# Transposed x, a new joint order of the engines, zero-padded operands, and bf16 halves of x and the queries by GpSimd

## The diff under test

- The host also hands over x transposed (`xT`). The self-attention chunks load it, and TensorE no longer transposes them. The cross-attention chunks are transposed as before.
- From the second chunk on, ScalarE copies the queries (and the transposed x of cross chunks) to SBUF in fp32 (`q_f`, `xT_f`), and GpSimd makes the two halves (`split_q`, `split_x`). ScalarE and VectorE made them before.
- The maxima of a chunk are laid out so that one transpose of 128 columns takes the place of four.
- Operands that used 3 or 64 of 128 rows (the biases, the last tile of the down projection) are padded with zeros to 128, and the matmul with the block-diagonal `vx_blk` becomes four with 32 columns.
- The written order of all five engines is new, in the loop and behind it, as are the numbers of maxima per part.

The core of the diff; the reordering is shown for one part of TensorE's loop and for GpSimd's loop:

```diff
-        bias3 = sb("bias3", [3, 2, HID], BF16)
-        ones3 = sb("ones3", [3, P], BF16)
+        bias3 = sb("bias3", [P, 2, HID], BF16)
+        ones3 = sb("ones3", [P, P], BF16)
...
+        xT_in = xtok.rearrange("p t n -> p (t n)").rearrange("p (k n) -> p k n", k=KT)
...
+        xT_f = sb("xT_f", [P, KT, CHUNK])
...
+        q_f = sb("q_f", [P, KT, CHUNK])
...
+                if not is_cross(s):
+                    sp.dma_start(xT_in[:, :, :], t["xT"][s].rearrange("(k p) n -> p k n", p=P)).then_inc(A.x_in.sem, 16)
+                    return
...
-                for tt in range(TILES):
-                    last = nc.tensor.transpose(bank_of(use).bitcast(BF16)[0:4 * PAIRS, tt * P:(tt + 1) * P],
-                                               nm_tok[s % 2][:, tt, :, :, :].rearrange("p j h g -> p (j h g)"),
-                                               identb[:, :])
-                last.then_inc(fill_of(use), 1)
+                nc.tensor.transpose(bank_of(use).bitcast(BF16)[:, 0:P],
+                                    nm_tok[s % 2][:, :, :, :, :].rearrange("p j h g t -> p (j h g t)"),
+                                    identb[:, :]).then_inc(fill_of(use), 1)
...
-                    nc.tensor.matmul(ps_o[:, :], vx_blk[par][:, grp, :], pr[1][:, 2, :],
-                                     start=False, stop=True, skip_group_check=True).then_inc(A.o_ps.sem, 1)
+                    for h in range(4):
+                        head = slice(32 * h, 32 * h + 32)
+                        last = nc.tensor.matmul(ps_o[head, :], vx_blk[par][:, grp, head], pr[1][:, 2, :],
+                                                start=False, stop=True, skip_group_check=True)
+                    last.then_inc(A.o_ps.sem, 1)
...
-                tiles = [(a, P if a < FFT - 1 else FFR) for a in range(FFT)]
-                split_matmul(ps_y[:, 0:HID], [(hT_hi[0:r, a, :], hT_lo[0:r, a, :]) for a, r in tiles],
-                             [(wdT[0][0:r, a, :], wdT[1][0:r, a, :]) for a, r in tiles],
+                split_matmul(ps_y[:, 0:HID], [(hT_hi[:, a, :], hT_lo[:, a, :]) for a in range(FFT)],
+                             [(wdT[0][:, a, :], wdT[1][:, a, :]) for a in range(FFT)],
...
+                    nc.tensor.matmul(ps_h[FFR:P, (FFT - 1) * P:FFT * P], zeros[:, :], identb[:, :], start=True, stop=True)
...
                     if g == 0:
+                        weigh(s - 1, 2)
+                        scores(s, g)
+                        first_tail(s, g)
+                        rows(1)
+                        transpose_weight(s, 8)
                         cross_tail(s, g)
-                        weigh(s - 1, 2)
-                        rows(1)
+                        transpose_weight(s - 3, 5)
+                        rows(1)
+                        rows(1)
+                        rows(1)
+                        rows(1)
+                        second_tail(s, g)
...
+                    act.wait_ge(A.x_split.sem, A.x_split.at(4 * (s - 2) + 2 * k + 2))
+                nc.scalar.copy(xT_f[:, k, :], bank_of(use)).then_inc(read_of(use), 1)
...
+                if s >= 2:
+                    act.wait_ge(A.q_split.sem, A.q_split.at(4 * (s - 2) + 2 * m + 2))
                 if is_cross(s):
                     act.wait_ge(prep_pool, 4)
-                    nc.scalar.activation(q_hi[:, m, :], bank_of(use), ACT.Identity, bias=bias_c[:, 0, m:m + 1],
-                                         scale=1.0).then_inc(A.q_hi.sem, 1)
+                    nc.scalar.activation(q_f[:, m, :], bank_of(use), ACT.Identity, bias=bias_c[:, 0, m:m + 1],
+                                         scale=1.0).then_inc(read_of(use), 1)
                 else:
-                    nc.scalar.copy(q_hi[:, m, :], bank_of(use)).then_inc(A.q_hi.sem, 1)
+                    nc.scalar.copy(q_f[:, m, :], bank_of(use)).then_inc(read_of(use), 1)
...
-                nc.scalar.copy(nm_rows[s % 2][:, :], bank_of(use).bitcast(BF16)[0:4 * PAIRS, 0:CHUNK]
-                               ).then_inc(read_of(use), 1)
+                nc.scalar.copy(nm_rows[s % 2][:, :], bank_of(use).bitcast(BF16)[:, 0:P]).then_inc(read_of(use), 1)
...
+            def split_x(s, k):
+                if not 1 <= s < NS:
+                    return
+                if is_cross(s):
+                    pool.wait_ge(*emptied(("x", s, k)))
+                else:
+                    pool.wait_ge(A.x_in.sem, A.x_in.at(s + 1))
+                x = xT_f if is_cross(s) else xT_in
+                if k == 0:
+                    for m in range(2):
+                        pool.wait_ge(*filled(("q", s - 1, m)))
+                        if not is_cross(s - 1) and (s - 1) % NCHUNK == 0:
+                            pool.wait_ge(*filled(("k", s - 1, m)))
+                            pool.wait_ge(*filled(("v", s - 1, m)))
+                nc.gpsimd.tensor_copy(xT_hi[:, k, :], x[:, k, :]).then_inc(A.x_split.sem, 1)
+                pool.wait_ge(A.x_split.sem, A.x_split.at(4 * (s - 1) + 2 * k + 1))
+                nc.gpsimd.tensor_tensor(xT_lo[:, k, :], x[:, k, :], xT_hi[:, k, :], ALU.subtract
+                                        ).then_inc(A.x_split.sem, 1)
+
+            def split_q(s, m):
+                if not 1 <= s < NS:
+                    return
+                pool.wait_ge(*emptied(("q", s, m)))
+                pool.wait_ge(A.q_out.sem, A.q_out.at(2 * s))
+                nc.gpsimd.tensor_copy(q_hi[:, m, :], q_f[:, m, :]).then_inc(A.q_split.sem, 1)
+                pool.wait_ge(A.q_split.sem, A.q_split.at(4 * (s - 1) + 2 * m + 1))
+                nc.gpsimd.tensor_tensor(q_lo[:, m, :], q_f[:, m, :], q_hi[:, m, :], ALU.subtract
+                                        ).then_inc(A.q_split.sem, 1)
...
-            for s in range(-1, NS - 1):
+            for s in range(-2, NS - 1):
                 for g in range(PAIRS):
                     if g == 0:
                         zero_above(s, g)
                     if g == 1:
+                        split_q(s + 2, 1)
                         zero_above(s, g)
+                        quant_norm(s - 3)
                     if g == 2:
                         zero_above(s, g)
                     if g == 3:
-                        quant_norm(s - 3)
                         zero_above(s, g)
+                        split_x(s + 3, 0)
+                        deviation(s - 2)
+                        split_max(s + 1)
                     if g == 4:
-                        split_max(s + 1)
+                        split_x(s + 3, 1)
                         zero_above(s, g)
                     if g == 5:
                         zero_above(s, g)
-                        deviation(s - 2)
-                        quant_round(s - 3)
                     if g == 6:
                         zero_above(s, g)
+                        quant_round(s - 3)
                     if g == 7:
                         zero_above(s, g)
-                    if s == 4 and g == 3:
+                        split_q(s + 3, 0)
...
+        "xT": np.asarray(x).reshape(BATCH * NCHUNK, CHUNK, HID).transpose(0, 2, 1),
```

More of the change, by code:

```diff
@@ L118, in middle_uses @@
     for s in range(-3, NS - 1):
[L119 to L127, removed]
+        for uses in ((),
+                     (("q", s + 2, 1), ("out", s - 1, 2), ("v", s + 2, 1)),
+                     (("y", s - 2, 1), ("x", s + 3, 0)),
+                     (("v", s + 2, 0), ("out", s - 1, 3), ("heads", s - 1, 0), ("heads", s - 1, 1)),
+                     (("y", s - 1, 0),),
+                     (("x", s + 3, 1), ("out", s, 0)),
+                     (("max", s + 1, 0), ("out", s, 1), ("k", s + 3, 0), ("q", s + 3, 0)),
+                     (("k", s + 3, 1),)):
+            order += [u for u in uses if 0 <= u[1] < NS and (u[0] not in "kv" or u[1] % NCHUNK == 0)
+                      and (u[0] != "x" or is_cross(u[1]))]
     order += [("y", NS - 3, 1), ("heads", NS - 2, 0), ("out", NS - 2, 2), ("out", NS - 2, 3), ("heads", NS - 2, 1),
-              ("out", NS - 1, 0), ("y", NS - 2, 0), ("out", NS - 1, 1), ("y", NS - 2, 1), ("out", NS - 1, 2),
-              ("out", NS - 1, 3), ("heads", NS - 1, 0), ("heads", NS - 1, 1), ("y", NS - 1, 0), ("y", NS - 1, 1)]
+              ("out", NS - 1, 0), ("out", NS - 1, 1), ("y", NS - 2, 0), ("out", NS - 1, 2), ("y", NS - 2, 1),
+              ("out", NS - 1, 3), ("heads", NS - 1, 1), ("heads", NS - 1, 0), ("y", NS - 1, 1), ("y", NS - 1, 0)]
     return {use: (n % 2, n // 2) for n, use in enumerate(order)}
@@ L1036, in transpose_weight @@
                             last = nc.tensor.transpose(bank[0:r, at:at + P], wd_f[:, m, a * P:a * P + r], ident[:, :])
+                            if r < P:
+                                last = nc.tensor.matmul(bank[r:P, at:at + P], zeros[:, :], identb[:, :],
+                                                        start=True, stop=True)
                 last.then_inc(wt_ps, 1)
@@ L1186, in _ @@
                         first_tail(s, g)
```

(72 more changed lines are left out.)

551 lines of the change are left out of this document (247 added, 304 removed).

## What the kernel has to compute

```python
for start in range(0, S, 256):          # queries of one window
    end = start + 256
    scores = q[:, :, start:end] @ k[:, :, :end].T * scale   # all keys up to the window's end
    mask = jnp.triu(ones((256, end)), k=1)                  # so that query i sees the keys 0..i
    out = softmax(where(mask, neg, scores)) @ v[:, :, :end]
x = layernorm(x + concat(out) @ Wo.T)
x = layernorm(x + cross_attention(x, ctx, Wq, bq, Wk, bk, Wv, bv, Wo, bo))
xq = fp4(x)                              # blocks of 16, scale = amax / 6
h = silu(xq @ fp4(w_gate).T) * (xq @ fp4(w_up).T)
x = layernorm(x + fp4(h) @ fp4(w_down).T)
```

## Baseline

| what | value |
|---|---|
| median of 3 runs | 781.11 us (778.87 to 789.72) |
| the profiled execution, its own time | 786.79 us |
| span of its profile | 785.1 us |

### Its profile

One profiled execution on the slowest core, in us unless ns is written; L12 is line 12 of the kernel. 1 busy time (PEld: TensorE's weight loads), 2 busy tenths in 40 slices (PEclk: granted clock), 3 DMA queues, 4 the chain that ended last, 5 costly groups with the idle time before them and its releaser, 6 DMA issues.

```text
span 785.1 us, 17014 instructions
## 1 busy us (share of the span) xinstructions
PE 688.6 (88%) x5958; PEld 407.6 (52%) x5958; DVE 593.9 (76%) x1248; ACT 502.7 (64%) x767; POOL 415.6 (53%) x426
## 2 busy tenths in 40 slices
PE   5368999888988989999989989988759999999984
PEld 3124566555555544445444434445436777777763
DVE  3266688878888789888888978468737888888882
ACT  2115677756876775765776776977545777777762
POOL 4602334335444353161052373467977888888883
PEclk9669899999999899999999989999788999999997
DMA  3637366367457447527527431322111111112111
GB/s 112 127 68 172 81 126 127 100 116 154 117 109 143 115 74 141 139 58 134 141 55 162 124 57 54 121 77 95 47 61 56 60 54 60 60 60 60 60 41 34
DMA packets 83661, 73.63 MB, mean 94 GB/s; under 512 B 13321, under 2 KB 82953, under 8 KB 83468
## 3 DMA queue, kind: packets, MB, share of 16 engines
q1 hardware_dynamic: 82732, 72.37, 38.8%
q10 hardware_dynamic: 864, 0.39, 0.2%
HBM read 45.26 MB, written 26.85 MB: 92 GB/s over the span
## 4 chain that ended last, share of the span: by engine, by line
PE 52%; DVE 13%; DMA 12%; issue 9%; ACT 6%; SPq 4%; POOL 3%; POOLq 0%; DVEq 0%; ACTq 0%
PE psum L762 10%; PE psum L763 9%; PE psum L764 9%; DMA area_b<-q_d 7%; DVE nmax L1770 4%; PE psum L1096 3%; PE psum L862 3%; SPq L620 3%; DMA q_d<-q_lo 2%; PE psum L957 2%; PE psum L955 2%; PE psum L980 2%; PE psum L902 1%; ACT area_f L1445 1%; PE psum L897 1%
## 5 line engine op out<-in xcount | busy, mean ns | idle before, releaser
L1770 DVE TENSOR_REDUCE nmax<-psum 128x2 f32<-128x308 f32 (+4 forms) x368 | 206.4, 603 | 67.8 <-PE psum L870 42.6
L1399 ACT ACTIVATE area_f<-psum 128x1024 f32<-128x1024 f32 x128 | 131.7, 1029 | 60.6 <-PE psum L897 31.6
L2161 POOL TENSOR_SCALAR_AFFINE_SELECT area_f<-area_f 128x1024 f32<-128x1024 f32 x64 | 75.5, 1181 | 115.0 <-ACT area_f L1399 114.5
L762 PE MATMUL psum<-w_f,fT_hi 128*128 128x352 bf16 x256 | 80.9, 316 | 5.6 <-DVE area_f L1868 5.5
L763 PE MATMUL psum<-w_f,fT_hi 128*128 128x352 bf16 x256 | 80.8, 315 | 0.0
L764 PE MATMUL psum<-w_f,fT_lo 128*128 128x352 bf16 x256 | 80.8, 315 | 0.0
L2171 POOL CAST nm_tok<-nmax 128x64 bf16<-128x64 f32 x16 | 3.8, 237 | 139.5 <-DVE nmax L1770 86.7
L762 PE MATMUL psum<-w_hi,hT_hi 128*128 128x256 bf16 x192 | 56.1, 292 | 18.0 <-DVE area_f L1887 16.8
L862 PE MATMUL psum<-k_rows,area_b 48*128 48x256 bf16 (+3 forms) x512 | 43.3, 244 | 26.9 <-DMA area_b<-q_d 20.2
L1417 ACT COPY oT_raw<-psum 128x512 f32<-128x512 f32 x64 | 37.5, 586 | 38.6 <-PE psum L957 25.0
L1408 ACT ACTIVATE area_f<-psum 128x512 f32<-128x512 f32 x96 | 57.4, 598 | 6.1 <-PE psum L922 4.8
(11 more groups left out here) (204 smaller groups left out, 1866.1 us busy)
## 6 DMA issues: line engine op xcount, KB each, us to landing
area_b<-q_d SPq DMA_DIRECT2D x96, 128.0 KB, 5.1
area_f<-x_d SPq DMA_DIRECT2D x16, 512.0 KB, 3.9
area_f<-in_x SPq DMA_DIRECT2D x8, 512.0 KB, 3.8
q_d<-q_hi SPq DMA_DIRECT2D x16, 256.0 KB, 3.0
q_d<-q_lo SPq DMA_DIRECT2D x16, 256.0 KB, 3.3
area_f<-in_x SPq DMA_DIRECT2D x16, 256.0 KB, 4.1
x_d<-area_f SPq DMA_DIRECT2D x16, 256.0 KB, 3.7
x_d<-area_f SPq DMA_DIRECT2D x8, 512.0 KB, 3.0
```

The source lines that it names most:

```text
L762: nc.tensor.matmul(out, wh, xh, start=start and i == 0, stop=False)
L1399: nc.scalar.activation(probs[g % 4][:, 0:2, :], ps_t[:, 0:2, :], ACT.Exp).then_inc(A.probs.sem, 1)
L1770: nc.vector.tensor_reduce(nmax[s % 2][:, tt, j, g0:g0 + np_], ps[:, j, 0:np_ * wide].rearrange("p (g n) -> p g n", n=wide), X, ALU.max, ne ...
L2161: nc.gpsimd.affine_select(diagonal, diagonal, [[0, 4], [SPAN, 2], [0, 2], [1, SPAN]], ALU.is_ge, 0.0, base=0, channel_multiplier=-1).then_ ...
```

## A guess before measuring

The prediction took TensorE to bound the kernel, busy for 688.6 of 785.1 us. About 30 us of TensorE work saved, less 5 us given back for later query halves, landed 25 us lower: 756 us, between 739 and 776.

## On the chip

Change in run time: -3.4%.

| | before | changed |
|---|---|---|
| median of 4 runs | 785.41 us (778.87 to 789.82) | 758.96 us (754.70 to 761.95) |
| ratio | | 0.9662, 95% interval 0.9618 to 0.9707 |
| the profiled execution, its own time | 786.79 us | 754.7 us |
| span of its profile | 785.1 us | 753.0 us |

What follows compares the result with a forecast made beforehand.

Steps and rivals of the forecast that it cites:

- In all about 30 us, of work that runs back to back with no wait before it.: TensorE: fewer transposes of x and of the maxima and fewer changes of matmul shape together save about 30 us.
- those of the maxima: Attention, TensorE: three of four transposes of the maxima go, 48 at 0.106 us, saving 5.1 us.
- each change of shape: TensorE: going from 128 rows to 64 or 3 costs about 0.1 us, in and out 0.2 us.
- The padding, put at 12.8 us: Down projection and cross output projection bias: zero-padded operands remove one 0.2 us shape excursion in each of 2 x 32 places.
- The transposes of x, put at 11.5 us: Attention, TensorE: half of the x transposes go, 64 at 0.179 us, saving 11.5 us.
- the queries' wait, 24.4 us: Attention: TensorE stood still 24.4 us in seven waits for the queries' rows, on their way through DRAM.
- VectorE and ScalarE lose work that did not set the pace.: Attention: the engines other than TensorE have slack, so relieving VectorE and ScalarE was given no saving.
- GpSimd's pair at up to 2.4 us, a half of the queries 1.7 us later, 5 us given back.: GpSimd: 60 cast-and-subtract pairs, 144 us in all, fit some 310 us of idle time; later query halves cost 5 us.
- The reordering: Query path: the new order starts the queries' rows later, making room for their later halves; no saving of its own.
- The path to the other side: GpSimd, behind causal masks and FP4 rounding, delays queries and x 3 us in each of 16 chunks: 48 us lost; slower 0.08.

## Review

### Why the sum came out and its terms did not

The forecast was 756 us, and 758.96 us was measured. The total held; the account behind it mostly did not.

The main cause is the new written order where the attention ends and the feed-forward tiles begin. From the first exponentials of chunk 14, the last but one, to the gate projection of tile 8 the kernel before took 135.2 us and the changed kernel 115.3 us, 19.9 of the 26.5 us. Taking work from TensorE in the old order brought this stretch to 132.9 us; the new order behind the loop alone, on top of that, to 126.4 us; the new order throughout to 115.3 to 116.4 us in four kernels, whether GpSimd made the halves or VectorE at fitting places, and with x transposed by TensorE or not (about 120 us with VectorE's halves at unfit places). The kernels in the old order lie between 129 and 135 us there, so some 13 us of this are clear of what single executions differ by.

The whole kernel's ratios fit this. Taking the work from TensorE (padding, fewer transposes, x loaded transposed) in the old order gives 8.5 us: 774.3 us, ratio 0.9892. The new order behind the loop added to it gives about 12 more, the intervals just overlapping: 769.9 us, ratio 0.9742. The new order of the loop and GpSimd's halves give the last 6 together, to 0.9662, these intervals overlapping too. Neither of these two is a gain without the other: GpSimd's halves in the old order of the other engines took 787.8 us, ratio 0.9995, and the new order throughout with the halves on ScalarE and VectorE took 770.7 us, 0.9769, or 793.0 us, 1.011, with the halves at unfit places. The traces show the pairing in the eight self chunks: 223 to 230 us in the old order with VectorE's halves or the new one with GpSimd's, 237 to 239 us with either one crossed.

- *"In all about 30 us, of work that runs back to back with no wait before it."* This is the step that failed. TensorE's busy time did fall by about the amounts named: the 64 transposes are gone (22.9 to 10.8 us), those of the maxima went from 6.8 to 3.9 us, and each change of shape is 0.1 us shorter. But time was counted per instruction, as if no wait could take it up. All of it together was worth 8.5 us, not 30. The padding, put at 12.8 us, measured 1.003 (0.998 to 1.008) alone, with 3.7 us gained over tiles 8 to 31. The transposes of x, put at 11.5 us, cost 3 us within the noise when put back, and none in the self chunks, which take 224 to 226 us with or without them. What TensorE no longer had to do there it spent waiting: in the self chunks it was busy for 9.6 us less, and its waits ahead of the matmuls of the row maxima, the first to read the queries' rows, rose from 11.8 to 25.0 us. Half of the 25.0 us, two waits of 6.2 and 6.3 us, ends right behind a landing of the queries from DRAM. With the loads of the feed-forward weights moved out of the queries' way they fell to 4.5 and 3.8 us and these chunks took 223.4 us; that the queries' way sets the pace of all eight is read from the waits and not shown. The forecast had named the queries' wait, 24.4 us, and then priced the work as if it were not there. It also misread where the wait lies: 16.2 of the 24.4 us come before the first exponentials, and 6.0 in the self chunks.
- *"VectorE and ScalarE lose work that did not set the pace."* Half right. VectorE's load did not set the pace: busy for 181.1 us of the self chunks before and 164.5 us after, it left them at 226.1 and 225.9 us, and in the old order, with TensorE's work taken away, 179.5 us of it went with 224.6 us. But in the new order the halves put back on VectorE, 20 us more of its time, made the self chunks 11.5 us slower with the same matmuls in the same order. TensorE's waits on VectorE, summed over the whole kernel, were 52.9 us with the halves there and 30.1 us with them on GpSimd. Whether it is VectorE's time that counts or the PSUM bank, which is free after ScalarE's copy alone once GpSimd makes the halves, was not separated.
- *GpSimd's pair at up to 2.4 us, a half of the queries 1.7 us later, 5 us given back.* The pair is 0.65 and 1.24 us, 1.9 us in all. The sign depends on the order: about 8 us lost in the old one (0.9892 to 0.9995, the intervals just overlapping), about 8 gained in the new (0.9769 to 0.9662, against the one set of places for VectorE's halves that was tried). The Trainium skill, GPSIMD Engine Reference, Engine selection, has GpSimd about twice as slow as VectorE at operations with two inputs. The trace agrees roughly, a median of 1.16 against 0.69 us, and the slower engine was still the better place in the new order.
- *The reordering was given no term of its own*, only credit for making room. It has one, and its clearest piece lies where the forecast did not look, behind the loop. The stretch from chunk 15 to feed-forward tile 8 fell from 105.3 to 92.3 us, and to 92.9 us with the halves on VectorE. Moving up the sum that the next down projection waits for cut that wait from 18.4 to 7.6 us.
- *The path to the other side (GpSimd late behind masks and rounding, 799 us)* was a true danger: with all of the change but the new order, and GpSimd's own calls placed by hand, the kernel took 802.1 us. It lost 28 us against the same work without GpSimd's halves, not 48, so that the figure is near 799 us is chance.

The total came out by luck, because two errors offset each other: TensorE's work was put at 30 us and brought 8.5, the order and GpSimd together were put at a loss of 5 and brought 18.

Open stays how much the cross chunks up to chunk 14 give at all: 174.5 us before and 166.5 us in the changed kernel, but 167.0 us with TensorE's work alone taken away, and 181.2 us with the self chunks' transposes put back, though that kernel has the changed kernel's work there. Open stays also what else holds the self chunks at 226 us, as the collision of the feed-forward weights' loads with the queries' DMA accounts for 2.5 us in one profile: with those loads moved ahead in each step the kernel took 753.5 us, ratio 0.9565, but the intervals overlap and the profiled spans are equal.

### What to carry to other kernels

Work taken from the busiest engine is worth what the stretch it stands in gives up, so sum it by stretch, against the wait that ends each one, before adding it over the kernel. When work moves to another engine, price it together with the order of calls: the same move was worth minus 8 or plus 8 us here by the order around it, and a move into unfit places cost 22 us more. One profile of each kernel does not tell stretches apart by a few per cent: a stretch counts where several kernels with the same code in it agree. To judge one half of a joint change, give the other half its own fair places, or the experiment measures the places.

### What the runs showed of the hardware

A TensorE that waits can lose twice. In the changed kernel TensorE ran at a granted clock of 1.00 from 230 to 242 us, stood still for 6 us behind the queries' DMA, and then ran at 0.50, which is the level of 1.2 GHz, for the next 6 us. Three kernels in the new order, with 6025 recorded matmuls each, differ only in who makes the halves and where, yet TensorE is busy for 646.3 us in the changed kernel, 660.0 with the halves on VectorE in good places, and 672.0 in bad ones, at a mean granted clock of 0.949, 0.936 and 0.926. Between the first and the last of the three, 25.7 of the 40.7 us of span are such longer busy time of the same matmuls. How much of that is the waits' doing is not shown: the four executions of the changed kernel alone run from 0.933 to 0.949, which takes in the second of the three kernels, and 0.926 lies below them.

An operation of VectorE on 44 elements in SBUF can take as long as one on 704. In the feed-forward loop of the kernel before, `scale_h` starts near the end of GpSimd's addition and takes 0.29 us; in the changed kernel it starts inside one and ends with it, after 0.83 us. First before, then changed (start us, us):

```profile
699.42 1.67 POOL L2266 TENSOR_TENSOR area_f<-area_f 128x704 f32<-128x704 f32 x1 [0.36 <-ACT area_f L1504]
700.84 0.29 DVE L1923 TENSOR_SCALAR scale_h<-amax_h 128x44 f32<-128x44 f32 x1
```

```profile
700.37 1.68 POOL L2321 TENSOR_TENSOR area_f<-area_f 128x704 f32<-128x704 f32 x1 [0.21 <-ACT area_f L1534]
701.25 0.83 DVE L1950 TENSOR_SCALAR scale_h<-amax_h 128x44 f32<-128x44 f32 x1
```

Over 32 tiles it went from 13.6 to 24.5 us, also in the kernel with the padding alone (24.6 us), so it is not the halves moved to GpSimd that do it; that it is how the two engines' operations lie to each other is read from such pairs. The Trainium skill, GPSIMD Engine Reference, Key points, says that GpSimd shares its SBUF interfaces with VectorE and that VectorE's two-port modes contend with it; the trace agrees in that the operation ends with GpSimd's, though no run here shows in which mode it ran.
